# Products with V in four column tiles of 32, and both units of scores first where a group holds products alone

**Profiler page.** One profiled execution on the slowest core, in us unless ns is written; L12 is line 12 of the kernel. 1 busy time (PEld: TensorE's weight loads), 2 busy tenths in 40 slices (PEclk: granted clock), 3 DMA queues, 4 the chain that ended last, 5 costly groups with the idle time before them and its releaser, 6 DMA issues.

```text
span 1469.8 us, 23040 instructions; the slowest of 8 cores (1460.7 to 1469.8 us)
## 1 busy us (share of the span) xinstructions
PE 1390.2 (95%) x8060; PEld 653.9 (44%) x8160; DVE 923.6 (63%) x1411; ACT 449.7 (31%) x535; POOL 130.0 (9%) x177
## 2 busy tenths in 40 slices
PE   4999999999998899999999999999999999999994
PEld 1434445555554444444444444444444444444442
DVE  0424377778776467556766767665766576647776
ACT  1211678888888311111011011001110111011146
POOL 5000000000002000000000000000000000000085
PEclk9989999999998999999999999999999999999997
DMA  9973144441228466674274284336543564336367
GB/s 157 207 128 63 30 82 88 87 81 38 57 45 148 97 183 189 172 123 92 43 129 87 43 133 97 58 58 109 96 83 58 88 113 87 58 66 117 76 225 262
DMA packets 55246, 152.68 MB, mean 104 GB/s; under 512 B 22112, under 2 KB 30560, under 8 KB 43360
## 3 DMA queue, kind: packets, MB, share of 16 engines
q0 software_dynamic: 26592, 98.71, 39.6%
q1 hardware_dynamic: 28544, 52.49, 11.7%
HBM read 216.31 MB, written 16.78 MB: 159 GB/s over the span
## 4 chain that ended last, share of the span: by engine, by line
PE 76%; DVE 9%; DMA 5%; issue 5%; ACT 2%; SPq 1%; POOL 1%; another core or an unknown queue 0%; DVEq 0%; ACTq 0%; POOLq 0%
PE PB L528 33%; PE PB L595 17%; PE PY L480 4%; PE KB L322 3%; PE OA L419 3%; PE OB L419 3%; PE KB L325 2%; PE SC L393 2%; DMA WK<-wk 2%; ACT ER L684 1%; PE PQ L431 1%; DMA QS<-Q 1%; DVE SM L806 1%; DVE SM L807 1%; DVE OS L809 1%
## 5 line engine op out<-in xcount | busy, mean ns | idle before, releaser
L528 PE MATMUL PB<-XV,VS 128*128 128x512 bf16 x1646 | 374.8, 379 | 2.9 <-DVE TD L927 1.1
L684 ACT ACTIVATE ER<-SC 128x1024 bf16<-128x1024 f32 x272 | 272.6, 1023 | 63.4 <-PE SC L395 60.3
L528 PEld LDWEIGHTS PB<-XV,VS 128*128 128x128 bf16 x1680 | 164.2, 98 | 199.9 <-issue 2.1
L595 PE MATMUL PB<-WD,At 128*128 128x512 bf16 x1135 | 250.4, 379 | 1.1
L595 PEld LDWEIGHTS PB<-WD,At 128*128 128x128 bf16 x1156 | 113.1, 98 | 136.4
L714 ACT COPY TS<-PB 128x512 f32<-128x512 f32 x42 | 24.2, 576 | 475.9 <-PE PB L528 475.9
L419 PE MATMUL OB<-ER,VV 64*128 64x512 bf16 (+7 forms) x768 | 155.6, 325 | 10.2 <-DVE OS L809 8.3
L419 PE MATMUL OA<-ER,VV 64*128 64x512 bf16 (+7 forms) x768 | 155.6, 324 | 8.6 <-DVE OS L809 6.8
L528 PE MATMUL PB<-XV,RAW 128*128 128x512 bf16 x659 | 157.6, 379 | 0.7
L865 DVE TENSOR_TENSOR VS<-RAW 128x1024 bf16<-128x1024 bf16 x210 | 139.5, 685 | 5.5 <-DVE RAW L855 5.3
L1073 DVE TENSOR_TENSOR Y<-PB,Y 128x512 f32<-128x512 f32 x128 | 87.7, 690 | 72.4 <-PE PB L595 66.0
(11 more groups left out here) (129 smaller groups left out, 1383.6 us busy)
## 6 DMA issues: line engine op xcount, KB each, us to landing
RAW<-wgu POOLq DMA_DIRECT2D x44, 1024.0 KB, 9.4
WD<-wd POOLq DMA_DIRECT2D x14, 1024.0 KB, 15.1
XT<-x POOLq DMA_DIRECT2D x16, 512.0 KB, 48.2
WQ<-wq POOLq DMA_DIRECT2D x16, 512.0 KB, 6.4
QS<-Q SPq DMA_DIRECT2D x64, 128.0 KB, 4.7
WO<-wo POOLq DMA_DIRECT2D x32, 256.0 KB, 12.6
XR<-xo SPq DMA_DIRECT2D x8, 1024.0 KB, 5.3
x<-XR SPq DMA_DIRECT2D x8, 1024.0 KB, 4.7
```

The source lines that it names most:

```text
L528: mm = t.matmul(PB[bk + b][:], w, XV[xi][:, dc * 512:(dc + 1) * 512], start=(first and dc == 0), stop=(dc == 7), skip_group_check=True)
L595: mm = t.matmul(bank[:], At[:, s * NO + i * 128:s * NO + (i + 1) * 128], pe_wd(g, j, s), start=(s == 0), stop=(s == G2 - 1))
L684: a.activation(ER[:, er:er + 1024], SC[u % 2][:], AF.Exp, bias=np.float32(EXPB), scale=np.float32(0.125)).then_inc(expd, 1)
```

**Old kernel.**

- time, median of 3 runs: 1468.39 us (1468.18 to 1468.69)
- the profiled execution: 1471.3 us; span of the slowest core 1469.8 us
- TensorE busy: 1390.2 us (95%), 8060 matmuls
- VectorE busy: 923.6 us (63%)
- ScalarE busy: 449.7 us (31%), of which exponentials 272.6 us
- products with V (L419): 768 matmuls into OA, 768 into OB
- scores (L393, L395): 384 matmuls each
- projection of queries in steps (L431): 864 matmuls

**Computes.**

```python
q = _apply_rope((x @ Wq).reshape(B, S, 32, 64).transpose(0, 2, 1, 3), cos, sin)
k = _apply_rope((x @ Wk).reshape(B, S, 8, 64).transpose(0, 2, 1, 3), cos, sin)
v = (x @ Wv).reshape(B, S, 8, 64).transpose(0, 2, 1, 3)
k, v = jnp.repeat(k, 4, axis=1), jnp.repeat(v, 4, axis=1)
scores = jnp.einsum('bhqd,bhkd->bhqk', q, k) / jnp.sqrt(64.0)
probs = jax.nn.softmax(jnp.where(causal, scores, neg), axis=-1)
out = jnp.einsum('bhqk,bhkd->bhqd', probs, v)
x = _layernorm(x + out.transpose(0, 2, 1, 3).reshape(B, S, D) @ Wo)
g = jax.nn.silu(_qlinear(x, wq_gate, s_gate)) * _qlinear(x, wq_up, s_up)
x = _layernorm(x + _qlinear(g, wq_down, s_down))
```

**Modification.** The products with V use tiles of 128 rows and 32 columns, four at a time: OA gets the two halves of the output of both heads, with the whole contraction in one pass, and OB gets the sums. In the first block of queries the sums are made for all four tiles; in the second the items with even numbers add up in tiles 0 and 2 and those with odd numbers in tiles 1 and 3, so that two items share one pass, and dve_norm adds the two parts. The items of the projection keep their two turns, and now come before the products of their group. Where a group has no such items, its two units of scores come first, back to back, and then its four products. OA is now read by the last step of dve_norm itself, without the copy to OS, and the next block waits for that step. At the end of the kernel two small steps of VectorE change places.

```diff
--- before.py
+++ after.py
@@ -149,7 +149,6 @@
         Q1 = at("Q1", 188, [128, NO], F32)
         SM = at("SM", 192, [128, 512], F32)
         RB = at("RB", 194, [128, 512], F32)
-        OS = at("OS", 196, [128, 512], F32)
         WK = [at(f"WK{i}", 64 + 4 * i, [128, 2048], BF16) for i in range(4)]
         WV = at("WV", 80, [128, 8192], BF16)
         CK = at("CK", 136, [128, NO], F32)
...
@@ -396,31 +395,45 @@
                               QT[64:128, qs:qs + w], start=True, stop=True)
             mm.then_inc(s_mm, 1)
 
-        def pe_pv(t, p, k, x, turn):
-            gp = p // 4
-            j, segs = PVS[k]
-            u = p * NU + j
-            if j in MASKED:
-                t.wait_ge(masked, p * NM + MASKED.index(j) + 1)
+        def pe_pv(t, items):
+
+
+
+            sm = []
+            for _, p, k in items:
+                gp = p // 4
+                j, segs = PVS[k]
+                u = p * NU + j
+                if j in MASKED:
+                    t.wait_ge(masked, p * NM + MASKED.index(j) + 1)
+                else:
+                    t.wait_ge(expd, u + 1)
+                if k in (0, 5) and (p or k):
+                    t.wait_ge(norm, 2 * p + (1 if k else 0))
+                er = (u % RING) * 1024
+                for n in segs:
+                    c, b, q0, w, off = SEGS[j][n]
+                    v = (c * 4 + gp) * 192
+                    for i in range(4):
+                        e = er + 512 * (i // 2) + off
+                        vi = v + (0, 32, 128, 160)[i]
+                        t.matmul(OA[32 * i:32 * i + 32, q0:q0 + w], VV[:, vi:vi + 32], ER[:, e:e + w],
+                                 start=k in (0, 5), stop=k in BLOCK_END and n == segs[-1], skip_group_check=True)
+                    sm.append((k, q0, w, er + off, v + 64))
+            order = []
+            if items[0][2] < 5:
+                for k, q0, w, e, v in sm:
+                    order += [(k, q0, w, e, v, i) for i in range(4)]
             else:
-                t.wait_ge(expd, u + 1)
-            if turn == 0 and k in (0, 5) and (p or k):
-                t.wait_ge(o_free, 2 * p + (1 if k else 0))
-            first, last = k in (0, 5) and turn == 0, k in BLOCK_END and turn == 1
-            er = (u % RING) * 1024
-            for n in segs:
-                c, b, q0, w, off = SEGS[j][n]
-                v = (c * 4 + gp) * 192
-                stop = last and n == segs[-1]
-                mm = None
-                for out, h in ((OA, 0), (OB, 1)) if x == 0 else ((OB, 0), (OA, 1)):
-                    hd = 0 if out is OA else 1
-                    e = er + 512 * hd + off
-                    mm = t.matmul(out[:, q0:q0 + w], VV[64 * h:64 * h + 64, v + 64 * hd:v + 64 * hd + 128],
-                                  ER[64 * h:64 * h + 64, e:e + w], start=first, stop=stop)
-            if turn == 1:
-                mm.then_inc(pv_mm, 1)
-            return mm
+                ev = [x for x in sm if x[0] % 2 == 0 or x[0] == 5]
+                od = [x for x in sm if x[0] % 2 and x[0] != 5]
+                for n in range(max(len(ev), len(od))):
+                    order += [x[n] + (i,) for x, o in ((ev, 0), (od, 1)) if n < len(x) for i in (o, o + 2)]
+            for k, q0, w, e, v, i in order:
+                e += 512 * (i // 2)
+                mm = t.matmul(OB[32 * i:32 * i + 32, q0:q0 + w], VV[:, v:v + 32], ER[:, e:e + w],
+                              start=k in (0, 5, 7), stop=k in BLOCK_END + (NPV - 2,), skip_group_check=True)
+            mm.then_inc(pv_mm, len(items))
 
         def pe_pj(t, p, d, x, turn):
             if d == 0 and turn == 0:
@@ -435,18 +448,12 @@
                 mm.then_inc(q_mm, 1)
             return mm
 
-        def pe_items(t, lo, hi, x, turn):
-
-            mm = None
-            for kind, p, k in ITEMS[lo:hi]:
-                if kind == "pv":
-                    mm = pe_pv(t, p, k, x, turn)
-                elif kind == "pj":
-                    mm = pe_pj(t, p, k, x, turn)
-            if turn == 0 and mm is not None:
+        def pe_pjs(t, items, x, turn):
+
+            for _, p, k in items:
+                mm = pe_pj(t, p, k, x, turn)
+            if turn == 0:
                 mm.then_inc(turned, 1)
-                return 1
-            return 0
 
         def pe_wo(t):
             for k, i in enumerate(TOKS):
@@ -626,16 +633,24 @@
             t.wait_ge(vone, 1)
             for u in range(LAG, NSLOT + LAG, 2):
 
-                g = (u - LAG) // 2
-                nt += pe_items(t, 4 * g, 4 * g + 4, g % 2, 0)
+                g = 2 * (u - LAG)
+                pjs = [it for it in ITEMS[g:g + 4] if it[0] == "pj"]
+                if pjs:
+                    pe_pjs(t, pjs, nt % 2, 0)
+                    nt += 1
                 if u < NSLOT:
                     pe_scores(t, u)
-                if nt:
+                    if not pjs:
+                        pe_scores(t, u + 1)
+                if pjs:
                     t.wait_ge(turned, nt)
-                pe_items(t, 4 * g, 4 * g + 3, 1 - g % 2, 1)
-                if u < NSLOT:
-                    pe_scores(t, u + 1)
-                pe_items(t, 4 * g + 3, 4 * g + 4, 1 - g % 2, 1)
+                    pe_pjs(t, pjs, nt % 2, 1)
+                for h in range(2):
+                    pvs = [it for it in ITEMS[g + 2 * h:g + 2 * h + 2] if it[0] == "pv"]
+                    if pvs:
+                        pe_pv(t, pvs)
+                    if h == 0 and pjs and u < NSLOT:
+                        pe_scores(t, u + 1)
             pe_wo(t)
             pe_plain(t)
             for g in range(NGR):
@@ -803,19 +818,25 @@
         def dve_norm(v, p, b):
             n = 2 * p + b
             v.wait_ge(pv_mm, NPV * p + BLOCK_END[b] + 1)
-            v.transpose(SM[0:64, :], OA[64:128, :])
-            v.transpose(SM[64:128, :], OB[0:64, :]).then_inc(n_t, 1)
-            v.tensor_copy(OS[0:64, :], OA[0:64, :])
-            v.tensor_copy(OS[64:128, :], OB[64:128, :]).then_inc(o_free, 1)
+            v.transpose(SM[:], OB[:]).then_inc(n_t, 1)
             v.wait_ge(n_t, n + 1)
-            v.reciprocal(RC[:], SM[:].rearrange("p (c j) -> p c j", j=32)[:, :, 0]).then_inc(n_r, 1)
+            sums_ = SM[:].rearrange("p (c j) -> p c j", j=32)[:, :, 0]
+            if b == 0:
+                v.reciprocal(RC[:], sums_).then_inc(n_r, 1)
+            else:
+                for i in range(4):
+                    sw = v.tensor_copy(RC[32 * i:32 * i + 32, :], sums_[32 * (i ^ 1):32 * (i ^ 1) + 32, :])
+                sw.then_inc(n_s, 1)
+                v.wait_ge(n_s, 2 * p + 1)
+                v.tensor_tensor(RC[:], sums_, RC[:], ALU.add).then_inc(n_s, 1)
+                v.wait_ge(n_s, 2 * p + 2)
+                v.reciprocal(RC[:], RC[:]).then_inc(n_r, 1)
             v.wait_ge(n_r, n + 1)
             v.transpose(RB[:].rearrange("p (c j) -> p c j", j=32),
                         RC[:].unsqueeze(2).to_broadcast([128, 16, 32])).then_inc(n_b, 1)
             v.wait_ge(n_b, n + 1)
-            v.wait_ge(o_free, n + 1)
             o = p * NO + b * 512
-            v.tensor_tensor(AO[:, o:o + 512], OS[:], RB[:], ALU.mult).then_inc(norm, 1)
+            v.tensor_tensor(AO[:, o:o + 512], OA[:], RB[:], ALU.mult).then_inc(norm, 1)
 
 
         DV = []
@@ -1093,10 +1114,10 @@
             dve_yadd(v, 7, 0)
             dve_row(v, 6)
             dve_yadd(v, 7, 1)
+            dve_yadd(v, 7, 2)
             dve_blk(v, 0)
-            dve_yadd(v, 7, 2)
+            dve_yadd(v, 7, 3)
             dve_blk(v, 1)
-            dve_yadd(v, 7, 3)
             v.wait_ge(y_ev, 32 * LASTG + 32)
             yb = Y[:, 7 * 2048 + 1536:8 * 2048]
             v.tensor_tensor(yb, yb, SDB[:, 1536:], ALU.mult).then_inc(f_m, 1)
```

More of the change, by code:

```diff
@@ L234, in build_program @@
         norm = sem("norm")
-        o_free = sem("o_free")
+        n_s = sem("n_s")
         wo_in = [sem(f"wo_in{i}") for i in range(4)]
```

**Predicted.** The prediction took TensorE to bound attention. Its terms, minus 19, plus 23, minus 9, plus 6, minus 8 and plus 2, summed to minus 5 us, giving 1463 us, range 1442 to 1484.

**Outcome.** The edit hardly moved the run time (+0.35%).

| | before | changed kernel |
|---|---|---|
| time, median of 6 runs each | 1468.29 us (1466.45 to 1468.69) | 1472.36 us (1470.79 to 1475.31) |
| ratio to the kernel before | | 1.0035, 95% interval 1.0024 to 1.0046 |
| span of the slowest core | 1469.8 us | 1472.6 us |

The account below looks back on a forecast made before the run.

Parts of the forecast that it names:

- the side that had 34%: Whole kernel: the outcome slower by over 0.2%, given chance 0.34, against 0.54 faster and 0.12 within 0.2%.
- Two units of scores back to back: Attention, scores on TensorE: they wait for an exponential now and then, adding 2 us.
- four column tiles would run side by side: Products with V on TensorE: an item's output costs one pass of about 0.217 us per 512 columns, instead of two.
- the feared 0.27 us: Products with V: incomplete overlap makes a 0.217 us pass take 0.27, adding 24 us over some 450 passes, about 1487 us.
- The columns of the products: Products with V on TensorE: 5.5 passes go, saving 1.2 us a pair, 19 us in all.
- A change of tile shape at 0.11 us: TensorE, between products and scores or projections: 12 to 14 changes a pair, adding 1.4 us a pair, 23 us in all.
- halved sums lie on TensorE's path: Second block of queries: an item's sums cost half a pass, and everything lies on TensorE's path.
- the wait for VectorE's copy: TensorE's wait for the copy of OA and OB, 11.2 us in the stretch, mostly goes: 8 us saved.
- the waits of an item's second half for its first: Products with V: some three of 8.5 waits for the first turn go, each about 0.2 us, saving 9 us.
- Narrow segments: Products with V: four weight loads and four matmuls for 64 to 192 columns add 0.4 us a pair, 6 us.
- The bound of 50 us: Attention: with ScalarE alone needing 16.7 us a pair against about 20.2, up to 50 us over 16 pairs at best.

**Why the prediction was wrong.**

**What was forecast.** About 5 us faster, 1463 us, with 54% on faster. It came out slower, 1472.36 us against 1468.29 (ratio 1.0035), which lies in the range and on the side that had 34%.

**The main cause.** Putting both units of scores first in groups that hold products alone costs more than the change's tiles gain. The second unit needs the buffer that the last unit of the group before filled; with no products between them, TensorE waits for that exponential. This wait grew from 5.0 to 21.4 us. With the second unit put back behind two of the products, everything else as changed, the wait fell to 7.8 us and the kernel took 1460.46 us beside 1468.11 of the kernel before (ratio 0.9954 instead of 1.0035, 12 us), although it then changes tile shape more often. The order saves two changes of shape in each of six groups in 17, 0.61 us a pair of heads, and pays 1.40 us a pair for it.

**The step that failed.** The forecast gave the new order one small term: "Two units of scores back to back wait for an exponential now and then: 2 us." The mechanism was named and its size was wrong by a factor of eight: 16.4 us more than before in the profile's waits of the slowest core. By the starts of the matmuls it is 1.75 us a pair where there was none, 28 us if all 16 pairs had it. The profile before has the price that was needed, 1.02 us for an exponential:

```profile
L684 ACT ACTIVATE ER<-SC 128x1024 bf16<-128x1024 f32 x272 | 272.6, 1023 | 63.4 <-PE SC L395 60.3
```

A unit of scores takes 0.22 us, and the last unit of one group can stand 0.64 us ahead of the next group's first (so in the changed kernel's trace), so the second unit of such a group has little to hide the exponential. In the changed kernel four of the six such groups in two pairs of heads waited, 0.5 to 1 us each.

**A step that was missing.** The forecast had no term for bringing in TensorE's instructions. The changed kernel has more of them (2560 matmuls for the products with V where there were 1536, each with its load of weights), and 34 of their 16 KB blocks are moved between 165 and 495 us on the slowest core where it was 28. Where a block moved some 5 to 7 us into a burst of weight loads, and not just ahead of it, TensorE stood still at the same place on five of eight cores: 4.29 us on the slowest core, with the granted clock at 0.52 for 7 us behind it, nearly always at its lower level of 1.2 GHz. These stops are 3.3 us on the mean of the cores, and 0.0 before. With the weight loads started three units of scores later they were 0.6 us and the ratio was 1.0005 instead of 1.0035, so they cost some 4.4 us; with the bursts only made shorter they were 4.5 us. The number of blocks is the same with the loads later, so it is when they move, and not how many there are, that those 4.4 us go by. The Trainium skill, in Runtime: NRT & Kernel Launch, section Instruction fetch mechanics, says that instructions come in blocks of 16 KiB and that crossing a block is mostly hidden. The trace agrees in both: its packets have 16 KB, and of the 278 blocks that the eight cores of the changed kernel moved between 165 and 495 us, 14 were followed by a stop of over 0.3 us. But the few that are not hidden took up to 4.29 us each.

**Steps that held.**
- That four column tiles would run side by side. A pass of four takes what its columns take, 0.216 us for 512, so the feared 0.27 us did not come. The columns of the products fell by 1.07 us a pair (forecast 1.2).
- A change of tile shape at 0.11 us, read from the stretch where 64-row and 128-row tiles alternate. It measured 0.107 us, 1.50 us a pair or 24 us in all (forecast 23). The Trainium skill, in TensorEngine Tiling (Array Packing), section Key Properties, says that a change of the tiling mode drains the engine. The trace agrees as far as it goes: a gap of 0.107 us stands at each change; what the engine does in it no run shows.
- That halved sums lie on TensorE's path. With the sums made for all tiles again the kernel took 1488.17 us, 12.8 us more than the changed one by the ratios; the columns of its products grew by 1.13 us a pair, and the wait ahead of the scores gave back only 0.16 of it.

**Terms that were only off in size.** The waits that go were undersized: the wait for VectorE's copy went from 15.1 to 0.9 us (forecast 8 us of gain), and with the waits of an item's second half for its first 2.06 us a pair went, 33 us in 16 pairs, where the two terms together had 17 us or 1.06 a pair. Narrow segments cost nothing that shows (forecast 6 us): small gaps are 0.23 us a pair against 0.27. Together these two were 22 us in the change's favour. Counted the same way, the exponentials' wait was 26 us over its 2, and the stops 4.4 us over nothing; with some 2 us fewer columns saved, 1 more for the changes of shape, 2 more between scores and projections, and 2.5 back in the last two pairs, minus 5 becomes about plus 6, where 5.1 was measured. Such a sum is an estimate, as it takes a steady pair 16 times. The bound of 50 us for what could be had at best does not follow from its own figures: 20.2 less 16.7 us, 16 times, is 56. Nothing hung on it.

**What stays open.** Why a block of instructions is late when it meets a starting burst was not traced inside the DMA engines; shown is only that moving the burst takes most of the stops away and shortening it doesn't. When a block is asked for is not in the trace, and meeting a burst is not enough for a stop: in the kernel before a block moved at 270.4 us on the slowest core, inside a burst, and nothing stood still. The kernel with the second unit put back and the loads later, both at once, was not run, nor was the exchange of the two steps of VectorE at the end, behind whose place the trace has 1.0 us less on the mean of the cores.

**What to carry to other kernels.**

When two engines alternate through two buffers, moving the producer's two steps together to save a switching cost can turn the consumer's step into a wait; price it as one consumer step (here 1.02 us) less the work that still lies between, and compare it with the switches saved (0.107 us each). A price read from another stretch of the same trace, as that of the change of tile shape here, can be trusted more than a word like "now and then". When a change adds instructions to an engine that sets the time, look for stops with no releaser and for when its instruction blocks move beside the bursts of loads.

**What was not expected of the hardware.**

Four matmuls on 128 rows and 32 columns mostly start within 9 to 12 ns of one another and stream 512 columns in 0.216 us together, and behind passes of 448 and 64 columns the next pass mostly follows with a gap of 1 to 3 ns. The 14 stops at a block of instructions in the changed kernel came at only four places of the program, each on some of the cores (five of eight at the costliest); each ended 1.3 to 1.7 us after the block's packet had landed.
